# Two convolutions, token attention and a recurrence: row-pair chunks of 8 over two images in one buffer in place of chunks of 7 in one image

## The edit

Two images now share one buffer of 57 row pairs of normalised input (28, one of zeros, 28) and one of 58 odd-even rows of hidden values. Their 56 row pairs are seven chunks of 8 (448 columns); the fourth chunk of conv2 takes four rows from either image. Conv1 computes 58 rows in parts of 9, 8, 8, 9, 8, 8, 8 and runs over the row of zeros. The input of two images is prepared in eight pieces of 8, 8, 8, 4, 4, 8, 8, 8 row pairs, one or two to a chunk, where four pieces of 7 for an image were prepared in two of its four chunks. Group statistics are taken in the chunks 1 and 2 of a pair and finished in 3 and 4. The two chunks that meet the middle of an image are split in two DVE and ACT operations there, as is the one that meets both images. The reciprocal is written over its input. Of the recurrence's input, slots 0 to 4 are loaded during the first phase (0 to 6 before), and 5 and 6 after its last chunk.

```diff
-CPI = 4
-CP = PAIRS // CPI
-ODD_START = [0, CP + 1, 2 * CP + 1, 3 * CP + 1]
-ODD_COUNT = [CP + 1, CP, CP, CP]
+CPT = 7
+CP = 2 * PAIRS // CPT
+ODD_START = [0, 9, 17, 25, 34, 42, 50]
+ODD_COUNT = [9, 8, 8, 9, 8, 8, 8]
+XN_ROWS = 2 * PAIRS + 1
+H_ROWS = 2 * PAIRS + 2
+UNITS_X = [(0, 8), (8, 16), (16, 24), (24, 28), (28, 32), (32, 40), (40, 48), (48, 56)]
+UNITS_AT = [(3,), (4, 5), (6,), (7,), (0,), (1,), (2,)]
+UNITS_NEEDED = [2, 3, 4, 6, 7, 8, 8]
+UNITS_READ_BY = [1, 2, 3, 4, 4, 5, 6, 7]
-SLOTS_A = 7
+SLOTS_A = 5
...
-        xn_hi = cut_r(PAIRS, PW)
-        h_hi = cut_r(ODD_PAIRS, PW)
+        xn_hi = cut_r(XN_ROWS, PW)
+        h_hi = cut_r(H_ROWS, PW)
...
-            def conv(bank, src_hi, src_lo, n_conv, first, count, back):
-                o = grid(bank[:, 0:count * W])
-                spans = [(max(first, back - blk), min(first + count, src_hi.shape[1] + back - blk), blk) for blk in range(2)]
-                spans.sort(key=lambda span: span[0] - span[1])
+            def conv(o, rhs, n_conv, covers):
+                blocks = sorted(range(2), key=lambda blk: covers[blk][0] - covers[blk][1])
                 last = 2 * 3 * 3 - 1
                 n = 0
-                for a, b, blk in spans:
-                    rows = slice(a - back + blk, b - back + blk)
+                for blk in blocks:
+                    a, b = covers[blk]
                     for dx in range(3):
-                        for half, src in ((1, src_hi), (0, src_lo), (0, src_hi)):
-                            mm = pe.matmul(o[:, a - first:b - first, :], wk[:, n_conv, half, blk, dx, :],
-                                           src[:, rows, dx:dx + W], start=(n == 0), stop=(n == last))
+                        for half, src in ((1, 0), (0, 1), (0, 0)):
+                            mm = pe.matmul(o(a, b), wk[:, n_conv, half, blk, dx, :], rhs(src, blk, a, b, dx),
+                                           start=(n == 0), stop=(n == last))
                             n += 1
...
+                covers = [(max(first, 1 - blk), min(first + count, XN_ROWS + 1 - blk)) for blk in range(2)]
...
+            def conv2(k):
+                    if c == 3:
+                        two = t[:, a + blk:b + blk + 2, :].rearrange("p (s i) w -> p s i w", s=2)
+                        return two[:, :, 0:CP // 2, dx:dx + W]
...
-                        if c >= 2 and (nxt := next_image(it, k, last)):
-                            for j in (2 * c - 4, 2 * c - 3):
-                                prepare(*nxt[:2], j)
+                        for n, q_of, j in units_at(it, k, last):
+                            prepare(n, q_of, j)
...
-                        need(act, rs_done, g - 3)
+                        need(act, wx_done, g - 3)
...
-                        dve.reciprocal(rs_t[:, k % 2, :], sd_t[:, k % 2, :]).then_inc(rs_done, 1)
+                        dve.reciprocal(sd_t[:, k % 2, :], sd_t[:, k % 2, :]).then_inc(rs_done, 1)
...
-                        for slot in (7, 8, 12, 13):
+                        for slot in (5, 6, 13, 12, 11, 10):
                             load_wx(slot)
...
-            load_wx(9)
+            load_wx(7)
...
-            load_wx(10)
+            load_wx(8)
...
-            load_wx(11)
+            load_wx(9)
```

More of the change, by code:

```diff
@@ L39 @@
 PAIRS = H // 2
-CPI = 4
-CP = PAIRS // CPI
+GN_PARTS = 4
+GN_ROWS = PAIRS // GN_PARTS
+CPT = 7
+CP = 2 * PAIRS // CPT
 CN = CP * W
-ODD_START = [0, CP + 1, 2 * CP + 1, 3 * CP + 1]
-ODD_COUNT = [CP + 1, CP, CP, CP]
-H_AT = [0, 1, 1, 2]
-ODD_PAIRS = PAIRS + 1
+ODD_START = [0, 9, 17, 25, 34, 42, 50]
+ODD_COUNT = [9, 8, 8, 9, 8, 8, 8]
+H_AT = [8, 9, 9, 4, 9, 9, 0]
+H_F_ROWS = 17
+XN_ROWS = 2 * PAIRS + 1
[4 more added lines that the diff above has]
+UNITS_READ_BY = [1, 2, 3, 4, 4, 5, 6, 7]
 PW = W + 2
@@ L49 @@
 TURNS = B // UNROLL
-SLOTS = UNROLL * CPI
-CHUNKS = B * CPI
+SLOTS = UNROLL // 2 * CPT
+CHUNKS = B // 2 * CPT
+STATS = B // 2 * (CPT + 1)
 CLOCK_UP = 12
@@ L73 @@
 UNIT = STOK // 2
-OPERAND_WORDS = 2 * (PAIRS + ODD_PAIRS) * PW + 2 * 2 * 2 * 3 * P + 8 * CN + 4 * P
-WORK_WORDS = SLOTS_B * STOK - OPERAND_WORDS
-EXTRA_WORDS = 6850
+OPERAND_WORDS = 2 * (XN_ROWS + H_ROWS) * PW + 2 * 2 * 2 * 3 * P + 8 * CN + 4 * P
+WORK_WORDS = SLOTS_B * STOK - OPERAND_WORDS + 880
+EXTRA_WORDS = 5928
 def turns_of_streams():
@@ L159, in build_program @@
         probs = cut(2)
[L161 to L165, removed]
+        gn_st = cut(UNROLL, GN_PARTS, 6)
         cut_e = cutter(extra, EXTRA_WORDS)
         stage = cut_e(2, UNIT)
[L170 to L173, removed]
+        s_t, sd_t, sq_f = (stage.rearrange("p a n -> p (a n)")[:, 2 * k * CN:2 * (k + 1) * CN].rearrange(
+            "p (a n) -> p a n", a=2) for k in range(3))
         w_f = [stage[:, n, 0:2 * 3 * P].rearrange("p (k d m) -> p k d m", k=2, d=3)
@@ L177, in build_program @@
         v_sb = stage[:, 1, 2 * 3 * P:2 * 3 * P + HKV * P].rearrange("p (n m) -> p n m", n=HKV)
+        gn_mv = cut_e(UNROLL, 2)
+        gn_s = cut_e(5, UNROLL)
+        coef = cut_e(2, UNROLL)
+        coef_xb = cut_e(UNROLL, HKV)
         vec = cut_e(len(VECS))
@@ L183, in build_program @@
         eps = cut_e(1)
-        wx_st = cut_e(CHUNKS, 6)
+        wx_st = cut_e(STATS, 6)
         wx_s = cut_e(11)
@@ L257, in grid, with unit_rows, x_rows, splits @@
             return ap.rearrange("p (i w) -> p i w", w=W)
-        def rows_of(t, j):
-            return t[:, j * CP:(j + 1) * CP, 1:1 + W]
+        def unit_rows(t, j):
+            a, b = UNITS_X[j]
+            gap = j // 4
+            return t[:, a + gap:b + gap, 1:1 + W]
+        def x_rows(q, a, b):
+            return x_t[:, 2 * q:2 * q + 2, :, :].rearrange("p a i w -> p (a i) w")[:, a:b, :]
+        def splits(c, *at):
+            cuts = [c * CP] + [r for r in at if c * CP < r < (c + 1) * CP] + [(c + 1) * CP]
+            return list(zip(cuts, cuts[1:]))
@@ L263, in odd_parts, with in_chunk @@
+        def in_chunk(t, c, a, b):
+            return t[:, (a - c * CP) * W:(b - c * CP) * W]
         def odd_parts(c):
             a, b = ODD_START[c], ODD_START[c] + ODD_COUNT[c]
[L266 to L270, removed]
+            cuts = sorted({a, b} | {r for edge in (0, PAIRS, PAIRS + 1, H_ROWS - 1) for r in (edge, edge + 1) if a < r < b})
+            parts = []
+            for lo, hi in zip(cuts, cuts[1:]):
+                top, bottom = lo in (0, PAIRS + 1), lo in (PAIRS, H_ROWS - 1)
+                parts.append((slice(C, P) if top else slice(0, C) if bottom else slice(0, P), lo, hi))
+            return parts
@@ L272, in began, with next_pair @@
         def began(it, k, lag):
             return k >= lag or not isinstance(it, int) or it > 0
-        def next_image(it, k, last, step=1):
-            n = k // CPI + step
-            if last and n >= UNROLL:
-                return None
[L281 to L291, removed]
-                return None
-            images = 1 if last and n + 2 >= UNROLL else 2
-            return it * (UNROLL // 2) + n // 2 + 1, slice(n, n + images), it * UNROLL + n + 1 + images
+        def next_pair(it, k, last):
+            q = k // CPT + 1
+            if last and q > 1:
+                return None
+            return it * 2 + q, q % 2, it + q // 2
@@ new lines, in gn_event, with coef_event @@
+        def gn_event(it, k, last):
+            if isinstance(it, int) and it == 0 and k == 0:
+                return second_image
+            if k % CPT != 3 or not next_pair(it, k, last):
+                return None
+            n, q, _ = next_pair(it, k, last)
+            return n + 1, slice(2 * q, 2 * q + 2), n * 2 + 2
+        def coef_event(it, k, last):
+            if isinstance(it, int) and it == 0 and k == 1:
+                return second_image
+            return gn_event(it, k - 1, last) if k % CPT == 4 else None
@@ L296, in turns, with units_at, t_stores_before @@
+        def units_at(it, k, last):
+            n, q = it * 2 + k // CPT, k // CPT
+            if k % CPT >= 4:
+                if not next_pair(it, k, last):
+                    return []
+                n, q, _ = next_pair(it, k, last)
+            return [(n, q, j) for j in UNITS_AT[k % CPT]]
+        def t_stores_before(it, k):
+            return it * 16 * 16 + 16 * sum(4 if j % CPT == 3 else 2 for j in range(k % 2, k, 2))
         def turns(eng, turn):
@@ L355, in _, with store_t @@
                 load_x(b, b)
[L357 to L362, removed]
+            def store_t(it, k):
+                c, q = k % CPT, k // CPT
+                for a, b in splits(c, PAIRS):
+                    image = a // PAIRS
+                    for par in range(2):
+                        sp.dma_start(t_view[it * UNROLL + 2 * q + image, par, :, a - image * PAIRS:b - image * PAIRS, :],
+                                     grid(in_chunk(t_t[:, k % 2, :], c, a, b))[halves[par], :, :]
+                                     ).then_inc(t_out[k % 2], 16)
             def store_wx(it, j):
@@ L378, in turn @@
```

(196 more changed lines are left out.)

64 lines of the change are left out of this document (29 added, 35 removed).

## The program it belongs to

```python
# x: (32, 64, 56, 56) f32
x = x + relu(bn2(conv3x3(relu(bn1(conv3x3(gn(x)))))) + gn(x))   # gn: 32 groups of 2 channels
t = tokens(x)                                                    # (32, 3136, 64)
t = t + attention(ln(t))      # block-sparse; here a mean of values, one vector for each of two heads
Wx = ln(t) @ W.T
Wx = (Wx - mean(Wx)) * rsqrt(var(Wx) + eps) * gamma + beta        # mean and var over all images and tokens
y[k] = sigmoid(Wx[k] + y[k-1] @ V.T)                              # along the 3136 tokens of each image
t = t + y
```

## Where the time went without the edit

| what | value |
|---|---|
| time, median of 3 runs | 1247.75 us (1246.55 to 1247.86) |
| the profiled execution, its own time | 1246.26 us |
| the profiled execution, span | 1244.4 us |
| granted PE clock, mean of the span | 0.977 |
| PE busy | 1177.2 us (95%) in 6145 matmuls |
| DVE busy | 1040.8 us (84%) |
| ACT busy | 703.8 us (57%) |
| POOL busy | 637.4 us (51%) |
| chain that ended last, share of PE | 86%, of which the conv matmuls 68% |
| between 400 and 550 us | PE busy 150.00 us, DVE 129.45, ACT 86.22, POOL 73.04; clock 1.00 |

### Its profile

How to read it: one execution, slowest core, us unless ns; L and a number is a source line. 1 busy time by engine, 2 the same in 40 slices (tenths; PEclk the granted TensorE clock), 3 DMA queues, 4 the chain that set the end, 5 groups by cost and what they waited for, 6 DMA issues and landing times.

```text
span 1244.4 us, 20116 instructions
## 1 busy us (share of the span) xinstructions
PE 1177.2 (95%) x6145; PEld 1112.0 (89%) x6145; DVE 1040.8 (84%) x1372; ACT 703.8 (57%) x1441; POOL 637.4 (51%) x562
## 2 busy tenths in 40 slices
PE   5999999999999999999999999999999997999870
PEld 4999999999999999999999999999999996665540
DVE  5688888888888888888888888888889888998768
ACT  3555666555666555665555555555656553776530
POOL 3455555454545455545454545455545451059991
PEclk9999999999999999999999999999999998999885
DMA  9243444444444444444545454545452327939997
GB/s 144 50 75 70 79 71 76 76 76 75 77 77 77 77 77 77 77 77 77 128 77 124 78 126 80 118 82 117 81 121 56 95 57 248 334 116 367 420 393 307
DMA packets 363183, 156.03 MB, mean 125 GB/s; under 512 B 351712, under 2 KB 352640, under 8 KB 361088
## 3 DMA queue, kind: packets, MB, share of 16 engines
q1 hardware_dynamic: 362016, 154.96, 51.7%
q10 hardware_dynamic: 1120, 0.50, 0.2%
HBM read 78.35 MB, written 77.07 MB: 125 GB/s over the span
## 4 chain that ended last, share of the span: by engine, by line
PE 86%; DVE 4%; POOL 4%; ACT 2%; DMA 2%; issue 1%; SPq 0%; DVEq 0%; ACTq 0%
PE bank L516 68%; PE bank L602 5%; PE bank L539 2%; PE bank L550 2%; PE bank L556 2%; PE bank L549 2%; PE bank L540 2%; PE bank L554 2%; PE bank L555 2%; POOL wxB L798 1%; POOL wxA L798 1%; DVE wxB L995 1%; DMA wxB<-wx_scratch 1%; ACT wxB L719 1%; POOL extra L798 1%
## 5 line engine op out<-in xcount | busy, mean ns | idle before, releaser
L516 PE MATMUL bank<-operands 128*128 128x392 f32 (+2 forms) x4608 | 891.9, 347 | 1.3 <-POOL operands L744 1.3
L516 PEld LDWEIGHTS bank<-operands 128*128 128x128 f32 x4608 | 842.7, 188 | 8.8 <-issue 1.9
L948 DVE RECIPROCAL extra<-extra 128x392 f32<-128x392 f32 x128 | 332.2, 2595 | 106.8 <-ACT extra L694 106.4
L759 POOL TENSOR_TENSOR operands<-extra,operands 128x392 fp32r<-128x392 f32 x128 | 138.8, 1084 | 305.2 <-ACT operands L677 305.2
L666 ACT ACTIVATE work<-bank,extra 64x56 f32<-64x56 f32 (+2 forms) x192 | 110.3, 574 | 164.1 <-PE bank L516 163.6
L759 POOL TENSOR_TENSOR operands<-work,operands 128x392 fp32r<-128x392 f32 x128 | 132.3, 1033 | 114.6 <-DVE operands L913 114.6
L677 ACT ACTIVATE extra<-bank 128x392 f32<-128x392 f32 x128 | 63.6, 497 | 207.6 <-PE bank L550 207.6
L751 POOL TENSOR_TENSOR operands<-work,operands 128x392 fp32r<-128x392 f32 (+1 forms) x128 | 126.6, 989 | 90.4 <-ACT operands L666 88.9
L929 DVE BATCH_NORM_STATS2 extra<-work 128x392 f32 (+1 forms) x128 | 117.2, 916 | 14.1 <-DVE work L922 11.1
L744 POOL TENSOR_TENSOR operands<-work,operands 128x392 fp32r<-128x392 f32 x128 | 120.6, 965 | 12.0 <-ACT operands L650 12.0
L908 DVE SCALAR_TENSOR_TENSOR work<-extra,work 128x392 f32<-128x392 f32 x128 | 106.6, 833 | 13.3 <-DVE extra L901 10.6
(11 more groups left out here) (103 smaller groups left out, 1162.6 us busy)
## 6 DMA issues: line engine op xcount, KB each, us to landing
work<-x SPq DMA_DIRECT2D x64, 392.0 KB, 6.3
t_scratch<-work SPq DMA_DIRECT2D x256, 98.0 KB, 2.4
wx_scratch<-work SPq DMA_DIRECT2D x64, 392.0 KB, 5.8
wxB<-wx_scratch SPq DMA_DIRECT2D x9, 1568.0 KB, 13.2
wxA<-wx_scratch SPq DMA_DIRECT2D x7, 1568.0 KB, 9.1
wxB<-t_scratch SPq DMA_DIRECT2D x14, 784.0 KB, 10.8
wxA<-t_scratch SPq DMA_DIRECT2D x14, 784.0 KB, 9.0
out<-wxB SPq DMA_DIRECT2D x14, 784.0 KB, 7.2
```

Source lines behind the costliest of these rows:

```text
L516: mm = pe.matmul(o[:, a - first:b - first, :], wk[:, n_conv, half, blk, dx, :], src[:, rows, dx:dx + W], start=(n == 0), stop=(n == last))
L759: pool.tensor_tensor(lo[:, n, :], whole[:, n, :], f32(hi[:, n, :]), ALU.subtract).then_inc(signal, 1)
L948: dve.reciprocal(rs_t[:, k % 2, :], sd_t[:, k % 2, :]).then_inc(rs_done, 1)
```

## A guess before measuring

TensorE was taken to bound the steady part, by the sum of its matmul intervals. About +9 us over 16 pairs, +2.5 at the end, 0.5 at the first chunk and 0 for loads made +12 us: 1259 us, range 1248 to 1267.

## Measured

The kernel now needs 0.53% more time.

The changed kernel takes 1253.94 us (median of 5, 1252.88 to 1255.66), the kernel before 1247.75 us (median of 5). The ratio is 1.0053, 95% interval 1.0038 to 1.0068: slower by 6.2 us. The spans of the two profiled executions are 1244.4 and 1252.1 us, 7.7 us apart, so the traces show slightly more than the medians.

A forecast was written before the change was run, and what follows sets the result against it.

The forecast's parts named there:

- A wider conv matmul costs what its columns cost: Steady-part conv matmuls: 0.476, 0.469 and 0.470 ns per column at three widths, so having fewer of them saves nothing.
- The rival: Every matmul has about 20 ns fixed, 448 columns take 207 ns, fewer matmuls outweigh the zeros: 1243 us; chance of faster 0.11.
- The row of zeros costs 0.5 us for two images: Conv1 multiplies 114 rows instead of 112 per tap and term, at 26.3 ns a row: 27.0 us instead of 26.5.
- +0.55 us for two images, about +9 us over 16 pairs: Steady part: conv1 grows by the zeros, conv2 stays 26.5 us, other matmuls give nothing; +0.55 us a pair, about +9 us.
- The seven others of a chunk: Non-conv matmuls of two images fall from 56 to 49 at 203 to 206 ns, about 10.0 us still, so no gain.
- +3 us at the ends: Chunks a seventh wider, unhidden at the phase's ends: about +2.5 us from last conv1 to scan, about 0.5 us at first chunk.
- The two slots loaded later cost nothing: Two more slots load at the end instead of earlier; streams starting the scan don't need most of them: 0.

## Review

### Why the prediction was right in direction and too large in size

**The main cause.** The time rose because conv1 now also multiplies the row of zeros between the two images: 18 passes over a row of 56 columns for each two images, at about 26 ns. With 17 row passes taken out of that same chunk again, so that a part of conv1 is left out, and everything else of the change kept, the kernel took 1246.83 us, against 1253.94 us with them; the kernel before took 1247.75 us, and 1248.28 us when it was run again. The wider matmuls, from which a gain could have come, brought 0.13 us for two images (63.54 to 63.41 us), about 2 us in all, and the ends of the phase took that back.

**"A wider conv matmul costs what its columns cost": right.** The forecast read 0.476, 0.469 and 0.470 ns per column at 336, 392 and 448 columns from the kernel before, and 210.6 ns for 448 columns. After the change, 448 columns took 210.6 ns. This is the step on which the direction stood. The rival, some 20 ns fixed in every matmul, would have put 448 columns at 207 ns and the kernel at 1243 us. When both kernels read contiguous runs instead of padded rows, the intervals were 178.9 ns for seven rows and 203.9 ns for eight, which leaves 178.9 - 7 x 25.0 = 4 ns that doesn't grow with the rows; over whole periods it came to some 6 ns. That is far from 20 ns, and the change still cost 4.5 us there.

The Trainium skill, page "TensorE: Matmul & The Clock Gate", section "Back-to-back issue gap", gives columns / 2.4 + 2.5 ns for the gap of a single matmul taken by itself at the upper clock. An estimate by it is 165.8 ns for 392 columns and 189.2 ns for 448. Its constant is small, as in these traces; its price of a column is not theirs: 0.42 ns on the page, 0.470 here over padded rows and 0.455 over contiguous ones, at a granted clock of 1.00. The measurement decides.

**"The row of zeros costs 0.5 us for two images": right.** Taking 17 row passes out of the chunk gave back 0.43 us; 18 come to 0.46 us.

**"+0.55 us for two images, about +9 us over 16 pairs": the term that was mis-sized.** A period grew by 0.30 us, and 16 times that is 4.8 us. The forecast put the conv matmuls of two images at 53.5 us after and 16 x 3.31 = 52.96 us before. They measured 53.57 and 53.15 us, as most groups of eighteen take a little more than 3.31, so the difference is 0.42 us and not 0.54. The seven others of a chunk were said to give nothing, 10.0 us before and after; 56 of them had taken 10.11 us, where 49 now take 10.00. Together that is a quarter of a microsecond too much for each two images, and 16 times that is 4 us.

**"+3 us at the ends": right in size, with a row misread.** The first conv1 starts 0.44 us later, against 0.5 forecast. From the end of the last conv1 to the first scan matmul it is 30.40 us instead of 27.35, +3.05 against 2.5. The forecast took a group of matmuls at 1018.44 us for the last conv1. It is a conv2; the last conv1 starts at 1022.48 us and ends at 1025.55, which does lie some 27 us ahead of the scan. Nor is this stretch without convolutions: two conv2 lie in it, which take 7.61 us instead of 6.60. They belong to the 16 pairs too, so that the forecast counted them in both terms. Counted once, what lies between the start of the first conv1 and the end of the last grew by 3.09 us.

**"The two slots loaded later cost nothing": not settled.** From the first scan matmul to the end it is 1.12 us longer in these two executions, 192.62 against 191.50 us. With the row passes taken out, which loads the slots in the same way, it was 191.89 us, and between the two kernels with contiguous reads the difference was 0.35 us, 190.49 against 190.14 us. The chain of waits took another way through the scan: the share of POOL is 8% instead of 4% and that of PE 83% instead of 86%, and so it is with the row passes taken out; with the contiguous reads it is 86% of PE and 4% of POOL in both kernels. No run changed the order of the loads alone, so what this microsecond comes from stays open.

Summed: 0.44 + 3.09 + 3.05 + 1.12 = 7.7 us between the profiled executions, 6.2 us between the medians, against 12 forecast.

### What to carry to other kernels

Before making matmuls wider to have fewer of them, read the interval (the distance between starts) of two widths that the kernel already has: if the price per column is the same, little is left to gain, here 0.13 us in 63.5. Then count the rows that the new tiling adds, for they are paid in full here: one row of zeros in 57 outweighed 43 matmuls fewer. A difference for one period (here two images) has to be taken between whole periods of the trace, as a small error is multiplied by the number of periods.

### What the hardware showed that was not expected

The pattern that a matmul reads has a price. Rows of 56 columns at a distance of 58 words took 183.9 ns for 392 columns and 210.6 ns for 448, one contiguous run of as many took 178.9 and 203.9 ns, 3% less, all at a clock of 1.00. Over the kernel before that made 24 us. Whether the distance between rows or the number of levels in the pattern makes the difference, and whether that of the read or of the output, wasn't tried.

A queue of weight loads that looks full need not be the limit. Before, the loads were busy 63.12 of 63.54 us with 188 ns each; after, 57.05 of 63.84 us. The matmuls were no faster per column for it (0.469 ns before at 392 columns, 0.470 after at 448), and in the kernel before those of 336 columns had followed each other at 159.8 ns, under the duration of a load.
